# Node stage of a graph layer: variances in front of the second reset with epsilon in PSUM, squares from sums

### What does this kernel compute?

```python
gi = agg @ w_ih.T + b_ih
gh = x @ w_hh.T + b_hh
r = sigmoid(i_r + h_r); z = sigmoid(i_z + h_z)
n = tanh(i_n + r * h_n)
x_new = (1.0 - z) * n + z * x
y = gamma * (x_new - mean(x_new)) / sqrt(var(x_new) + 1e-5) + beta
out = layernorm(x + y)          # (s - mean(s)) / sqrt(var(s) + 1e-5)
```

### What does the change do?

The variances' instruction goes in front of the second reset. It now adds epsilon from a PSUM tile that is set once, as a `scalar_tensor_tensor` with one operand in PSUM, and not as a `tensor_scalar`. ScalarE squares `sum - 256 * value` in place of `value - mean`, for both norms, so that its sums are 256 cubed times the variance and the factor is 1/D**3. So the result's mean has no instruction of its own (`less2` goes), and the squares of the state wait for the update and not for the mean behind it. The state's mean, `less1`, stays, since `scale` uses it.

```diff
-        rows_ps = psum("rows_ps", [P, 1, D])
+        rows_ps = psum("rows_ps", [P, D + 2 * ROWS])
-        gamma_ps = rows_ps[:, 0]
+        gamma_ps = rows_ps[:, 0:D]
+        eps_ps = rows_ps[:, D:].rearrange("p (a j) -> p a j", a=2)
...
-            def squares_of(which, rows, less, sums_of):
+            def squares_of(which, rows, sums, spread_of):
                 for j in range(ROWS):
-                    ins = act.activation(squares[:, which, j], rows[:, j], ACT.Square, bias=less[:, j:j + 1],
-                                         accum_out=sums_of[:, j:j + 1])
+                    ins = act.activation(squares[:, which, j], rows[:, j], ACT.Square, bias=sums[:, j:j + 1],
+                                         scale=-float(D), accum_out=spread_of[:, j:j + 1])
...
             def square_state(t):
-                act.wait_ge(less1_set, t.n + 1)
+                act.wait_ge(new_set, t.n + 1)
...
             def square_result(t):
-                act.wait_ge(less2_set, t.n + 1)
+                act.wait_ge(resid_set, t.n + 1)
...
             dve.wait_ge(rows_kept, 1)
+            dve.memset(eps_ps, EPS_NORM).then_inc(eps_set, 1)
+            dve.wait_ge(eps_set, 1)
...
                 ins.then_inc(resid_set, 1)
-                dve.wait_ge(resid_set, t.n + 1)
-                dve.tensor_scalar(less2[:, t.slot], sum2[:, t.slot], -1.0 / D, None, ALU.mult).then_inc(less2_set, 1)
...
-                dve.tensor_scalar(var_eps[:, t.slot], spread[:, t.slot], 1.0 / D, EPS_NORM,
-                                  ALU.mult, ALU.add).then_inc(var_set, 1)
+                dve.scalar_tensor_tensor(out=var_eps[:, t.slot], in0=spread[:, t.slot], scalar=1.0 / D ** 3, in1=eps_ps,
+                                         op0=ALU.mult, op1=ALU.add).then_inc(var_set, 1)
...
             def turn_shift(t):
-                dve.scalar_tensor_tensor(out=shift[:, t.slot], in0=less2[:, t.slot], scalar=1.0,
+                dve.scalar_tensor_tensor(out=shift[:, t.slot], in0=sum2[:, t.slot], scalar=-1.0 / D,
...
                     scale(t.at(-2), 1, ROWS)
+                if peeled is None or 2 <= peeled < blocks + 3:
+                    variances(t, peeled)
                 if live(peeled, 0):
                     reset(t, 1)
                 if live(peeled, -1):
                     low_x(t.at(1), 1)
-                if peeled is None or 2 <= peeled < blocks + 3:
-                    variances(t, peeled)
```

More of the change, by code:

```diff
@@ L954, in node_part @@
         less1 = sb("less1", [P, 2, ROWS], F32)
-        less2 = sb("less2", [P, 2, ROWS], F32)
         spread = sb("spread", [P, 2, 2, ROWS], F32)
@@ L975, in node_part @@
         spread_clear = sem("spread_clear")
+        eps_set = sem("eps_set")
         rows_kept = sem("rows_kept")
@@ L994, in node_part @@
         resid_set = sem("resid_set")
-        less2_set = sem("less2_set")
         squared2_set = sem("squared2_set")
@@ L1106, in gates @@
                                ACT.Sigmoid).then_inc(gates_set, 1)
-            def squares_of(which, rows, less, sums_of):
+            def squares_of(which, rows, sums, spread_of):
                 for j in range(ROWS):
-                    ins = act.activation(squares[:, which, j], rows[:, j], ACT.Square, bias=less[:, j:j + 1],
-                                         accum_out=sums_of[:, j:j + 1])
+                    ins = act.activation(squares[:, which, j], rows[:, j], ACT.Square, bias=sums[:, j:j + 1],
+                                         scale=-float(D), accum_out=spread_of[:, j:j + 1])
                 return ins
             def square_state(t):
-                act.wait_ge(less1_set, t.n + 1)
-                squares_of(0, new[:, t.slot], less1[:, t.slot], spread[:, t.at(2).slot, 0]).then_inc(squared1_set, 1)
+                act.wait_ge(new_set, t.n + 1)
+                squares_of(0, new[:, t.slot], sum1[:, t.slot], spread[:, t.at(2).slot, 0]).then_inc(squared1_set, 1)
             def square_result(t):
-                act.wait_ge(less2_set, t.n + 1)
-                squares_of(1, resid[:, t.slot4], less2[:, t.slot], spread[:, t.at(3).slot, 1]).then_inc(squared2_set, 1)
+                act.wait_ge(resid_set, t.n + 1)
+                squares_of(1, resid[:, t.slot4], sum2[:, t.slot], spread[:, t.at(3).slot, 1]).then_inc(squared2_set, 1)
             def normalise(t):
```

### Where does the old version spend its time?

How to read it: one execution, slowest core, us unless ns; L and a number is a source line. 1 busy time by engine, 2 the same in 40 slices (tenths; PEclk the granted TensorE clock), 3 DMA queues, 4 the chain that set the end, 5 groups by cost and what they waited for, 6 DMA issues and landing times. The chain is left out here.

```text
span 2528.1 us, 48435 instructions
## 1 busy us (share of the span) xinstructions
PE 2136.1 (84%) x13972; PEld 1822.5 (72%) x13972; DVE 1910.7 (76%) x5083; ACT 1419.2 (56%) x3398; POOL 1493.8 (59%) x1048
## 2 busy tenths in 40 slices
PE   4567679999999999999675888888888888888883
PEld 2244458998999999898564777777777777777773
DVE  5987765565566556565332999999999999999997
ACT  1044433333333333333211788888888888888887
POOL 1022244777777777777542666666666666666665
PEclk9999989999999999999887999999999999999997
DMA  8999999777777777777667999999999999999994
GB/s 324 393 393 395 395 391 321 139 144 135 139 142 142 137 139 141 140 136 138 120 100 222 290 319 315 322 307 324 310 324 309 322 314 318 318 312 324 309 324 124
DMA packets 210725, 645.53 MB, mean 255 GB/s; under 512 B 19760, under 2 KB 72242, under 8 KB 198190
## 3 DMA queue, kind: packets, MB, share of 16 engines
q1 hardware_dynamic: 149570, 465.43, 47.3%
q0 software_dynamic: 61120, 179.69, 39.5%
HBM read 310.86 MB, written 282.80 MB: 235 GB/s over the span
## 5 line engine op out<-in xcount | busy, mean ns | idle before, releaser
L404 POOL DMA_INDIRECT xe<-in_x_dram,gidx x392 | 392.4, 1001 | 165.4 <-issue 140.1
L1060 POOL TENSOR_TENSOR new<-x_in,cand 128x1024 f32<-128x1024 f32 x98 | 231.7, 2364 | 351.2 <-ACT cand L1101 351.2
L416 POOL DMA_INDIRECT sums<-total,sidx x196 | 313.4, 1599 | 159.6 <-DMA sums<-total,sidx 66.7
L518 ACT ACTIVATE sig<-hid_ps 128x512 f32<-128x512 f32 x98 | 58.6, 598 | 548.5 <-PE hid_ps L680 548.5
L1183 PE MATMUL nrz_ps<-hh_lo,nxt_hi 128*128 128x512 f32 x784 | 310.8, 396 | 0.0
L1183 PE MATMUL nrz_ps<-hh_hi,nxt_lo 128*128 128x512 f32 x784 | 310.6, 396 | 0.0
L1183 PE MATMUL nrz_ps<-hh_hi,nxt_hi 128*128 128x512 f32 x784 | 310.0, 395 | 0.0
L873 DVE SCALAR_TENSOR_TENSOR hid<-hid_ps,inv,sig 128x256 f32<-128x256 f32 x196 | 85.8, 479 | 218.7 <-ACT sig L518 218.7
L1224 DVE TENSOR_TENSOR rz<-nrz_ps,g_in 128x1024 f32<-128x1024 f32 x196 | 238.1, 1215 | 7.1 <-PE h_ps L1184 7.1
L1064 POOL TENSOR_TENSOR new<-new,rz 128x1024 f32<-128x1024 f32 x98 | 236.9, 2417 | 7.7
L1110 ACT ACTIVATE squares<-new,less 128x256 f32<-128x256 f32 x392 | 194.9, 499 | 69.1 <-DVE less L1243 69.1
(11 more groups left out here) (176 smaller groups left out, 6978.5 us busy)
## 6 DMA issues: line engine op xcount, KB each, us to landing
sums<-fill SPq DMA_DIRECT2D x131, 1152.0 KB, 5.8
g_in<-sums SPq DMA_DIRECT2D x97, 1536.0 KB, 8.9
x_beta<-beta_b SPq DMA_DIRECT2D x98, 512.0 KB, 5.4
x_in<-in_x_dram SPq DMA_DIRECT2D x97, 512.0 KB, 5.9
x_beta<-in_x_dram POOLq DMA_DIRECT2D x97, 512.0 KB, 5.9
out_dram<-result SPq DMA_DIRECT2D x97, 512.0 KB, 3.0
xe<-in_x_dram,gidx POOLq DMA_INDIRECT x392, 3.7
sums<-total,sidx POOLq DMA_INDIRECT x196, 6.0
```

Of the source, the lines that this page charges most:

```text
L404: pool.indirect_dma_start(out=xe[:, t.slot4, j, :], out_offset=None, in_=x[:, :], in_offset=bass.IndirectOffsetOnAxis(ap=gidx[:, t.slot4, ...
L416: pool.indirect_dma_start(out=sums[:, :], in_=total[:, t.total_slot, tile, :], in_offset=None, out_offset=bass.IndirectOffsetOnAxis(ap=sid ...
L1060: pool.tensor_tensor(new[:, t.slot], x_in[:, t.slot4], cand[:, t.slot], ALU.subtract).then_inc(diff_set, 1)
```

### What were the times without the change?

| what | value |
|---|---|
| median of three runs | 2527.7 us (2525.67 to 2531.21) |
| profiled execution, its own time | 2529.93 us |
| its span | 2528.1 us |
| TensorE busy in the span | 2136.1 us, 84% |
| VectorE | 1910.7 us, 76% |
| GpSimd | 1493.8 us, 59% |
| ScalarE | 1419.2 us, 56% |
| share of the chain that ended last | GpSimd 24%, VectorE 13%, ScalarE 5%, TensorE 1% |

### What was predicted before the run?

One loop across VectorE, ScalarE and GpSimd, 11.58 us a turn, paced the node stage, with VectorE the bound behind it; 0.52 us over about 95 turns saves 49 us, giving 2479 us, range 2464 to 2502.

### What happened to the run time?

The kernel now needs 2.6% less time.

The changed kernel took 2464.62 us (median of six runs, 2462.28 to 2469.37) against 2530.91 us for the kernel before in the same comparison: a ratio of 0.9742, 95% interval 0.9728 to 0.9757. That is 66.3 us less, or 0.68 us for each of the 98 blocks. The forecast was 2479 us, range 2464 to 2502.

The account below looks back on a forecast made before the run.

Parts of the forecast that it names:

- The loop and what the late root cost: Node stage: root starts some 0.5 us sooner; VectorE wins 0.29 us in front of shift, perhaps 0.1 more from overlap.
- The result's mean: Between the last accumulator read and the next addition of the mean; without its instruction 0.1 to 0.19 us a turn go.
- The sum: Both gains together: 0.39 to 0.58 us a turn, likeliest 0.52, over about 95 steady turns, 49 us.
- the move itself adds no work to VectorE: Variances put in front of the second reset: their move was said to add no VectorE work.
- The opposite way: Variances waiting for ScalarE's squares hold second reset, low part and products by 0.3 us a block: about 2557 us; slower, chance 0.02.
- The transfers as a limit: If the transfers' busy share of 0.98 means full, only about 0.23 us a turn, some 22 us, can be won.

### Why was the prediction right, and what it left out?

**The main cause.** One loop paced the node stage: VectorE adds the mean of the messages, ScalarE takes tanh, GpSimd takes a difference, a product and the root, and VectorE's shift, residual and next addition of the mean follow. Two pieces of it could go: the root started 0.57 us behind the product because VectorE issued the variances too late, and an instruction for the result's mean stood in front of the next block's addition. With the variances alone moved (in the new form) the kernel took 46.3 us less than before; with the result's mean alone taken out it took 18.5 us less; both together measured 66.3 us, 2530.91 to 2464.62. The timeline before shows the late root: VectorE's variances come last before the update, GpSimd's root waits for them, and `shift` stands 0.47 us behind the mean in front of it (start us, us, instruction, idle time before it and its releaser).

```profile
1918.01 0.16 DVE L1272 TENSOR_SCALAR var_eps<-spread 128x8 f32<-128x8 f32 x1
1918.08 0.42 DVE L1238 SCALAR_TENSOR_TENSOR new<-new,cand 128x256 f32<-128x256 f32 x1
1918.25 1.76 POOL L1074 TENSOR_TENSOR rstd<-var_eps,minus_half 128x8 f32<-128x8 f32 x1 [0.60 <-DVE var_eps L1272]
1919.57 0.17 DVE L1243 TENSOR_SCALAR less<-sum 128x4 f32<-128x4 f32 x1
```

**The loop and what the late root cost: right, with the term too small.** The forecast found the loop in the chain of waits and saw that VectorE does not win the whole 0.5 us by which the root moves. It priced the gain at 0.29 us of idle time, perhaps 0.1 more for small instructions that overlap again, 0.39 at most. With the variances alone moved the kernel took 46.3 us less over 98 blocks, 0.47 us. Where the forecast looked it was right: before, shift started 0.47 us behind the mean in front of it (1919.57 to 1920.04); now it starts 0.08 us behind, a gain of 0.39. The rest, which it put at nothing, lies elsewhere in VectorE's order: 0.04 us in front (from the start of the turn to the update VectorE took 7.71 us before and 7.67 after) and 0.03 us between shift and the end of the turn (1.91 us before, 1.88 with the variances alone moved). Whether the place or the new form of the variances saves the 0.04 us was not tried apart.

**The result's mean: right, at the top of its bounds.** The forecast gave 0.1 to 0.19 us. Taking it out alone, with the squares from sums, measured 18.5 us over 98 blocks, 0.19 us: nothing that the addition needs comes from the residual, so it starts beside the last accumulator read. Before, it stood behind an instruction of 0.17 us that itself had to wait for that read.

**The sum: too small, and its range wide enough by luck.** The forecast took 95 turns at 0.52 us, at most 0.58, which is 49 us and at most 55. The mean turn fell from 11.59 to 10.93 us, 0.66 us, and 98 of those are about 64.5 us of the measured 66.3. So the gain of a turn lay outside the sum's own bounds, mainly by the late root's term. The upper end of the sum gives 2473 us; the range went down to 2464 without a term for it, and the measured 2464.62 us lies inside by 0.6.

**What the forecast did not see: why the place was free.** It said that the move itself adds no work to VectorE, and took that from the order of instructions alone. Of the three forms that were run at the new place, it holds only for the one with epsilon in PSUM, which the change had; the forecast did not name the other two as a risk, so this part was luck. At the new place the instruction runs beside GpSimd's product of 2.42 us, which reads two SBUF tensors. With epsilon as an immediate, in a `tensor_scalar`, the instruction took 0.90 us there (median) and the kernel 2538.51 us, slower than before the change; with the same operation as in the change but epsilon in SBUF it took 0.89 us (median) and the kernel 2538.79 us. In both, the instruction ends within 0.04 us of GpSimd's product in all 72 turns between 1500 and 2340 us. At the old place, behind the product, the immediate form took 0.16 us, and the trace of before shows nothing of that cost.

The Trainium skill, "SBUF — State Buffer", in "Who interferes with whom", says that a VectorE instruction with two SBUF inputs contends with a GpSimd instruction that reads SBUF, that one with at most one SBUF input outside the two-port modes does not, and that a `tensor_scalar` can enter such a mode; the traces beside GpSimd's product agree: 0.89 us with two SBUF inputs, 0.15 us with one of them in PSUM, 0.90 us as a `tensor_scalar`, though no trace shows whether that one was in such a mode. They do not agree beside GpSimd's root, which reads SBUF too: VectorE's update, with two SBUF inputs, keeps its pace of 0.35 us an instruction there.

**The opposite way: did not occur.** The risk named was that the variances, waiting for ScalarE's squares in front of the second reset, hold that reset. After the change, ScalarE's squares of the result end at 1905.25 in a turn whose variances start at 1906.23, and VectorE shows no wait there:

```profile
1905.07 0.18 ACT L1111 ACTIVATION_READ_ACCUMULATOR squares<-resid,sum 128x1 f32 x1
1906.23 0.15 DVE L1273 SCALAR_TENSOR_TENSOR var_eps<-spread,rows_ps 128x8 f32<-128x8 f32 x1
```

**The transfers as a limit: wrong as a bound, and without effect.** The forecast let a busy share of 0.98 cap the gain at 22 us if it meant full. After the change the share is 1.02 at 331 GB/s; with one transfer of 512 KB a block left out it is 0.77, and the time is the same, 2465.02 against 2464.62 us. VectorE is busy 98.4 of 100 us in both and is the limit, as the forecast said.

### What carries over to other kernels?

Follow one turn of a pipelined loop through the chain of waits and ask of each gap which instruction could have been issued earlier; the gain goes by what the next engine waits for and not by how much sooner the instruction comes; here it was 0.47 us a block where that engine's row showed 0.29 us of idle time. Before a small VectorE instruction is moved, look at what GpSimd runs at the new place: if GpSimd reads SBUF there, the form that stayed free here was a `scalar_tensor_tensor` with one input in SBUF and the other in PSUM. One SBUF input was not enough by itself: the `tensor_scalar`, which has no other, was held as well. A transfer share near 1 need not be a limit; take a transfer away and see whether the time moves.

### What did the runs show of the hardware?

A VectorE instruction over eight values a partition took 0.15 us beside GpSimd's product when one of its two inputs lay in PSUM, and 0.86 to 1.06 us, always to the end of that product, when both lay in SBUF or when it was a `tensor_scalar` from SBUF. Not every pair holds each other up: VectorE's update reads two SBUF tensors while GpSimd takes the root of 128x8 values, from 1918.14 to 1919.81 after the change, and its four instructions, of which three lie wholly beside the root, start 0.34 to 0.35 us apart:

```profile
1918.44 0.41 DVE L1241 SCALAR_TENSOR_TENSOR new<-new,cand 128x256 f32<-128x256 f32 x1
1918.78 0.42 DVE L1241 SCALAR_TENSOR_TENSOR new<-new,cand 128x256 f32<-128x256 f32 x1
1919.12 0.42 DVE L1241 SCALAR_TENSOR_TENSOR new<-new,cand 128x256 f32<-128x256 f32 x1
1919.47 0.42 DVE L1241 SCALAR_TENSOR_TENSOR new<-new,cand 128x256 f32<-128x256 f32 x1
```

In the kernel with the variances at the new place and epsilon in SBUF, the second of these instructions starts beside the root (1915.00, the root ends at 1915.28) and the third behind it (1915.35), at the same 0.35 us. What sets product and root apart was not tried; the root's operands are 8 values a partition and the product's 1024.
